# Reading running counts back in fp32 products instead of two fp16 parts, in a graph network kernel

## The edit

The turned one-hot rows and the copied table become fp32. ScalarE's copy is the whole read-back; the subtraction on VectorE and the table `Jres` are gone, and TensorE makes four fp32 products for each column of edges. TensorE's next step is released by ScalarE's copy instead of by VectorE's subtraction.

```diff
-        hotT = [then(xs_flat, [P, HI], F16) for _ in range(4)]
-        J16 = [then(xs_flat, [P, ROWS], F16) for _ in range(2)]
-        Jres = [then(xs_flat, [P, ROWS], F16) for _ in range(2)]
+        hotT = [then(xs_flat, [P, HI]) for _ in range(4)]
+        J32 = [then(xs_flat, [P, ROWS]) for _ in range(2)]
...
-        counted, J16_ready, J_ready = rank_ready, rank_read, rank_done
+        counted, J_ready = rank_ready, rank_done
...
             def copy_counts(k):
                 take(act, counted)
                 for q in range(2):
-                    t = nc.scalar.activation(J16[k % 2][:, q * LO2:(q + 1) * LO2], J_ps[q][:, 0:LO2], ACT.Copy)
-                t.then_inc(J16_ready, 1)
+                    t = nc.scalar.activation(J32[k % 2][:, q * LO2:(q + 1) * LO2], J_ps[q][:, 0:LO2], ACT.Copy)
+                t.then_inc(J_ready, 1)
...
-                    for n, (table, q) in enumerate((t, q) for t in (J16[k % 2], Jres[k % 2]) for q in range(4)):
-                        t = nc.tensor.matmul(past[j], hotT[j][:, q * P:(q + 1) * P], table[:, q * LO:(q + 1) * LO],
-                                             start=(n == 0), stop=(n == 7), skip_group_check=True)
+                    for q in range(4):
+                        t = nc.tensor.matmul(past[j], hotT[j][:, q * P:(q + 1) * P], J32[k % 2][:, q * LO:(q + 1) * LO],
+                                             start=(q == 0), stop=(q == 3), skip_group_check=True)
...
-            link(v.memset(J16[0], 0.0))
-            link(v.memset(Jres[0], 0.0))
+            link(v.memset(J32[0], 0.0))
...
-            def rest_counts(k):
-
-                take(dve, J16_ready)
-                for q in range(2):
-                    ins = v.tensor_tensor(Jres[k % 2][:, q * LO2:(q + 1) * LO2], J_ps[q][:, 0:LO2],
-                                          J16[k % 2][:, q * LO2:(q + 1) * LO2], ALU.subtract)
-                link(ins)
-                dve.sem_inc(J_ready, 1)
...
                 for s in range(1, 15):
-                    rest_counts(s)
                     count_past(s - 1, i * 56)
```

## The program it belongs to

```python
edge_index = jnp.stack([src, dst])
h = jnp.maximum(_layernorm(x, axis=-1), 0.0)
x = x + _L0_gnn_ref(h, edge_weight, edge_index)

def _L0_gnn_ref(u, weights, edge_index):
    row, col = (edge_index[0], edge_index[1])          # src, dst
    diff = u[col] - u[row]
    weighted_diff = weights[:, None] * diff
    return jax.ops.segment_sum(weighted_diff, row, num_segments=u.shape[0])
```

## The kernel as it stood

| | |
|---|---|
| time, median of 3 runs | 4691.02 us (4686.94 to 4694.65) |
| profiled execution, its own time | 4679.12 us |
| span of that execution | 4677.3 us |
| TensorE busy (products / weight loads) | 1653.5 us (35%) / 1272.9 us (27%) |
| VectorE busy | 2692.8 us (58%) |
| ScalarE busy | 836.9 us (18%) |
| GpSimd busy | 3218.9 us (69%) |
| mean granted clock of TensorE | 0.624 |

### Its profile

The page is one execution under the profiler, slowest core; times in us unless marked ns, Lnnn a source line. Parts: engine busy times, 40 slices in busy tenths (PEclk is TensorE's granted clock), DMA queues, the critical chain, the costliest instruction groups (busy, mean ns, idle before and its releaser), DMA issues. The chain is left out here.

```text
span 4677.3 us, 43633 instructions
## 1 busy us (share of the span) xinstructions
PE 1653.5 (35%) x11155; PEld 1272.9 (27%) x11155; DVE 2692.8 (58%) x7385; ACT 836.9 (18%) x1563; POOL 3218.9 (69%) x3175
## 2 busy tenths in 40 slices
PE   6825532555555552431115454166553000000000
PEld 1212212555554552331115454144442000000000
DVE  8957764888888886852234342177775666661000
ACT  1001102333333331100001111044442111100000
POOL 0057777777777775577754777777775777767777
PEclk9967766877787786555555555556666555555555
DMA  7031141111111113201100000111111222210000
GB/s 255 15 126 26 28 147 39 40 40 40 40 43 40 40 41 112 103 14 14 15 11 18 26 25 24 26 51 53 53 53 40 59 59 59 59 33 13 13 13 12
DMA packets 152704, 224.32 MB, mean 48 GB/s; under 512 B 57562, under 2 KB 130098, under 8 KB 149938
## 3 DMA queue, kind: packets, MB, share of 16 engines
q1 hardware_dynamic: 47490, 154.53, 9.4%
q0 software_dynamic: 101008, 54.93, 6.8%
q10 hardware_dynamic: 4032, 12.85, 0.7%
HBM read 127.04 MB, written 111.09 MB: 51 GB/s over the span
## 5 line engine op out<-in xcount | busy, mean ns | idle before, releaser
L398 POOL DMA_INDIRECT XS<-x_table,idx_i x784 | 825.3, 1053 | 246.5 <-issue 243.2
L398 POOL DMA_INDIRECT got<-x_table,dst_i x392 | 384.0, 980 | 381.2 <-DMA x_table<-XS 250.2
L401 POOL DMA_INDIRECT x_table<-put,row_i x392 | 394.2, 1006 | 193.1 <-issue 123.4
L398 POOL DMA_INDIRECT XS<-x2s_table,kept x392 | 417.0, 1064 | 124.3 <-issue 124.3
L398 POOL DMA_INDIRECT got<-aug_table,src_i x392 | 403.4, 1029 | 129.9 <-issue 119.2
L401 POOL DMA_INDIRECT pay_table<-put,XS x392 | 400.9, 1023 | 119.5 <-issue 119.5
L401 POOL DMA_INDIRECT out_dram<-XS,kept x392 | 376.6, 961 | 150.0 <-issue 127.2
L915 PE MATMUL J_ps<-hot_lo,hot_hi 128*128 128x392 f16 x1584 | 363.2, 368 | 246.2 <-DVE hot_lo L1363 246.2
L947 PE MATMUL J_ps<-XS 128*128 128x196 f16 x1584 | 185.0, 281 | 439.1 <-PEq L351 438.9
L1101 DVE TENSOR_REDUCE sums<-XS 128x28 f32<-128x896 f32 (+1 forms) x113 | 108.8, 962 | 351.7 <-DMA XS<-x_table,idx_i 332.4
L947 PEld LDWEIGHTS J_ps<-XS 128*128 128x128 f16 x1584 | 156.2, 110 | 455.4 <-issue 450.1
(11 more groups left out here) (394 smaller groups left out, 4933.8 us busy)
## 6 DMA issues: line engine op xcount, KB each, us to landing
XS<-key_rows SPq DMA_DIRECT2D x99, 256.0 KB
x_table<-XS SPq DMA_DIRECT2D x1, 14112.0 KB, 36.8
aug_table<-XS SPq DMA_DIRECT2D x1, 14112.0 KB, 38.0
HD<-in_x_dram SPq DMA_DIRECT2D x2, 6272.0 KB, 21.5
x_table<-in_x_dram SPq DMA_DIRECT2D x1, 12544.0 KB, 54.2
XS<-x_table,idx_i POOLq DMA_INDIRECT x784, 2.3
XS<-x_table SPq DMA_DIRECT2D x28, 448.0 KB, 3.2
out_dram<-XS ACTq DMA_DIRECT2D x28, 448.0 KB, 2.5
```

The source lines that it names most:

```text
L398: return pool.indirect_dma_start(dest, None, table, bass.IndirectOffsetOnAxis(ap=rows, axis=0))
L401: return pool.indirect_dma_start(table, bass.IndirectOffsetOnAxis(ap=rows, axis=0), data, None)
```

## On the chip

Run time went up by 0.83%.

The changed kernel takes 4726.5 us (median of 4 runs, 4725.8 to 4731.2) where the kernel before took 4689.0 us beside it. The ratio is 1.0083, with a 95% interval of 1.0070 to 1.0097: 37.5 us more.

A forecast was written before the change was run, and what follows sets the result against it. GpSimd was taken to set the end, VectorE close behind; with TensorE becoming the pace, 30 us of growth in seven loops, less 11.5 us absorbed at the end, was put at about +17 us: 4707 us, range 4682 to 4765.

The forecast's parts named there:

- GpSimd sets the end, with VectorE close behind: In the stage before the change, GpSimd's back-to-back row transfers set the end; VectorE waits 30.5 us for the last scatter.
- Four fp32 products take 1.35 us, TensorE's step 7.5 us: Per step: four fp32 products of 196 columns take 1.35 us against about 0.7 for eight fp16; TensorE's step becomes 7.5 us.
- TensorE becomes the pace: In each step VectorE needs TensorE's sums first, so TensorE's 7.5 us step paces; VectorE alone would need about 5.3 us.
- Some 2 us lost at each restart: During VectorE's 12 us of edge arithmetic, four times a loop, TensorE falls idle and returns at half clock, losing some 2 us.
- Stretches of four steps grow by 1.5 us, of three by 0.7: VectorE's steps between edge arithmetic: four-step stretches grow about 1.5 us, three-step 0.7; 4.4 us a loop, 30 us in seven.
- The first 11.5 us vanish in VectorE's wait at the end: At the stage's end, the last 14 scatters need 19 of VectorE's 30.5 us wait, so 11.5 us absorb the first growth.
- The strongest other way: Counts made ahead hide more, VectorE's loss stays within 11.5 us, GpSimd sets the end: 4688 us; within 0.2% had chance 0.29.
- The gain of the removed subtraction: In every step, VectorE loses 1.04 us of subtraction and about 0.3 us of waiting for it.

## Looking back

### Why the forecast had the side right and the size too small

The forecast was 4707 us, some 17 us more than before; measured were 37.5 us more. The main cause of the 37.5 us is TensorE's restart at half clock after the 27 pauses in which VectorE does its edge arithmetic (`src_chunk`, after 4 of every 14 steps). The fp32 products made TensorE the engine that VectorE waits for, so that this restart, harmless before, came onto the path. With 72 fp16 products of zeros, 196 columns each, in each pause, which hold the granted clock at 0.97 instead of 0.89 (mean of 200 us), the same fp32 kernel took 4670.4 us, 0.15% less than the kernel before; with 24, which leave 5 us of idling, it stayed 0.9% above. In the kernel before, such products changed nothing (ratio 1.0002). "Stretches" are again VectorE's times between two pieces of edge arithmetic.

- GpSimd sets the end, with VectorE close behind: right. With one fp16 part read back in place of the fp32 table, VectorE needed 5.4 us a step (forecast 5.3) and the kernel took what it took before, ratio 0.9996.
- Four fp32 products take 1.35 us, TensorE's step 7.5 us: slightly low. The groups came every 1.60 us, 0.05 more than forecast, and the step was 7.75 us; the forecast's own sum, 1.35 + 4 x 1.55, is 7.55. From start to start, four fp32 products took 1.38 us of a group, its transposes 0.22, and sixteen fp16 products of the same width 1.35: one fp32 product costs 0.345 us, an fp16 one 0.084, a factor of 4.1. The page "FP8 and Floating Point Precision" of the Trainium skill, section "TensorE Precision Notes", gives four passes for true fp32, and this trace agrees.
- TensorE becomes the pace: right as far as VectorE waits for it, 177 us in all, but at full clock this pace costs no more than the removed subtraction had saved. With the 72 products in each pause VectorE still waited 132 us for the sums, and its stretches summed to 699.6 us, as in the kernel before; with one fp16 part, where it did not wait for TensorE, they summed to 562.3 us, 137 us less.
- Some 2 us lost at each restart: a little low. On TensorE's timeline the groups after a pause of the changed kernel come out 1.4 to 3.1 us later than at full clock, 2.5 us on average. With the 72 products the 28 stretches were 52.9 us shorter in all: 2.2 to 2.4 us each, but only 0.8 us for the seven that begin a loop, where the products mostly did not hold the clock.
- Stretches of four steps grow by 1.5 us, of three by 0.7, 4.4 us a loop and 30 us in all: this is the term that was mis-sized. The forecast gave no working for the 1.5 and the 0.7. They grew by 2.2 and 2.4 us, and by 1.4 and 1.6 us, 7.6 us a loop of 14 steps and 52.9 us in all; the edge arithmetic became 3.9 us shorter, and VectorE's way through the stage grew by 49.0 us. Of the 22.9 us by which the stretches exceed the forecast, the restarts of 2.5 us instead of 2 would make some 14 us, and the steps of 7.75 us instead of 7.5 some 10 us, at six such steps a loop; both are estimates, and no run measured the two apart.
- The first 11.5 us vanish in VectorE's wait at the end: right to the tenth. VectorE's wait for the last scatter fell from 30.54 to 19.05 us. 49.0 - 11.5 gives the measured 37.5 us, where 30 - 11.5 = 18.5 had been put at about 17.
- The strongest other way, TensorE keeping its full clock and the time staying at 4688 us: the kernel comes close to this when its pauses are filled, and not as changed.
- The gain of the removed subtraction was real but smaller than what the fp32 products cost: with these products and the subtraction kept, the kernel was 1.8% slower than before, so the removal was worth about 45 us.

### What to carry to other kernels

Before moving work to an engine that seems to have idle time, ask where its idle time lies: TensorE, busy for 56% of the stage, had most of its idle time in 27 pauses of 13 to 17 us, and at most 1.6 us in each of the steps to which the work was added. Its slow restart after a pause cost nothing here while VectorE paced, and became visible when TensorE did; look at the first products after each pause, not only at the mean clock. Where a pause can't be avoided, products that nobody reads can bridge it: here 72 did at the 21 pauses inside a loop, leaving 1.0 to 1.6 us of idling, and 24, leaving 5.1 us, did not. At the turns of the loop, where TensorE stopped twice, one filler was mostly not enough.

### What was not expected of the hardware

- 72 products with zero weights ahead of each pause, 6.2 us of work, were enough to hold the clock in most pauses: 0.97 to 0.99 on average over each 200 us of the stage, and the kernel ended 0.15% below the one before although it does 2,016 products more.
- 24 such products gave no measurable gain: 2 us of work in a pause of 7 us left the first group at 2.98 us, and the kernel at a ratio of 1.0090, where it is 1.0083 without them.
